# An attention and expert kernel on one core: value weights of all batches made in the first three steps, and the loop over batches written out

### What is the reference?

```python
mod = (_silu(c) @ wmod).reshape(8, 6, 1, 256)
sa, ca, ga, sb, cb, gb = (mod[:, i] for i in range(6))
ga = sign(ga) * maximum(abs(ga), 0.25)          # gb likewise; sign(0) = 1
h = layernorm(x) * (1 + ca) + sa
x = x + ga * attn(h)                            # below
h = layernorm(x) * (1 + cb) + sb
x = x + gb * experts(h)                         # top 4 of 32

# attn, for each batch and head, chunks of 128 rows
q, k, v = h @ Wq + bq, normalise(h @ Wk + bk), h @ Wv + bv
alpha, beta = sigmoid(h @ Walpha + balpha), softplus(h @ Wbeta + bbeta)
cla = cumsum(log(alpha + 1e-6))                 # within the chunk
y = ((q @ k.T) * beta * tril(exp(cla - cla.T))) @ v + exp(cla) * (q @ state)
state = state * exp(cla_end) + v.T @ (k * beta * exp(cla_end - cla))
```

### What does the change do?

The gated weights of batches 2 to 5 get memory of their own, in the last part of `gu_sb`, which is loaded in step 6; batches 0, 1, 6 and 7 keep the two buffers. The gate rows of batches 2 to 7 are loaded in one broadcast transfer into the part of `gu_sb` before it, which is loaded in step 5. GpSimd makes the weights of batches 1, 2 and 3 in step 0, of 4 and 5 in step 1, and of 6 and 7 in step 2. Later loads of `fmod` bring only the gated bias, half as many bytes. The hardware loop over steps 2 to 5 becomes straight code on every engine.

```diff
+        spare = gu_sb[:, GU_CUTS[GU_PARTS - 1]:E, :].rearrange("p e f -> p (e f)")
+        wvb_more = view(spare, 0, 4, KT, D + 4)
+        spare2 = gu_sb[:, GU_CUTS[GU_PARTS - 2]:GU_CUTS[GU_PARTS - 1], :].rearrange("p e f -> p (e f)")
+        ga_rows = view(spare2, 0, NB - 2, D)
+
+        def wvb_of(s):
+            return wvb_more[:, s - 2, :, :] if 2 <= s < 6 else wvb[:, s % 2, :, :]
...
         def steps(eng, body):
-            for s in (0, 1):
-                body(s, s // 2, s % 2, True, s >= 1, False, True)
-            with eng.Fori(1, NB // 2 - 1) as j:
-                for par in range(2):
-                    body(2 * j + par, j, par, True, True, True, True)
-            for s in (NB - 2, NB - 1):
-                body(s, s // 2, s % 2, True, True, True, s < NB - 1)
-            body(NB, NB // 2, 0, False, True, True, False)
+            for s in range(NB + 1):
+                body(s, s // 2, s % 2, s < NB, s >= 1, s >= 2, s < NB - 1)
...
-                def load_fmod(b):
-                    sp.dma_start(fmod[:, b % 2, :, :].rearrange("p a f -> p (a f)").unsqueeze(1),
-                                 mod_rows[b % NB:b % NB + 1, 0:2 * D].partition_broadcast(P))\
+                def load_fmod(b, first=1):
+                    sp.dma_start(fmod[:, b % 2, first:2, :].rearrange("p a f -> p (a f)").unsqueeze(1),
+                                 mod_rows[b:b + 1, first * D:2 * D].partition_broadcast(P))\
                         .then_inc(fmod_loaded[b % 2], 16)
...
                 load_x(2)
+                sp.dma_start(ga_rows[:, :, :], mod_rows[2:NB, 0:D].partition_broadcast(P)).then_inc(ga_loaded, 16)
...
                     sp.wait_ge(v_evac, NC * (s + 1))
-                    if s > 0:
-                        sp.wait_ge(wvb_ready, s + 1)
...
+                    if s == GU_PARTS - 1:
+                        sp.wait_ge(wvb_ready, NB)
                     if 1 <= s <= GU_PARTS:
                         load_gu(s - 1)
...
                 def step(s, j, par, f, a, r, n):
-                    if f and n:
-                        wait_apart(pool, (loaded, 16 * LOADS), (v_done, NC * s + 1), (fmod_loaded[1 - par], 16 * (j + 1 + par)))
-                        pool.tensor_tensor(wvb[:, 1 - par, :, 0:D], wv_sb[:, :, :],
-                                           fmod[:, 1 - par, 0:1, :].broadcast_to([P, KT, D]), ALU.mult)\
-                            .then_inc(wvb_ready, 1)
+                    if s == 0:
+                        wait_apart(pool, (loaded, 16 * LOADS), (fmod_loaded[1], 16), (wvb_ready, 1))
+                        make_wvb(1, fmod[:, 1, 0:1, :])
...
+                    if s < 3:
+                        later_wvb(s)
                     if r:
                         scatter_rows(s, par)
+
+                def make_wvb(b, row):
+                    pool.tensor_tensor(wvb_of(b)[:, :, 0:D], wv_sb[:, :, :], row.broadcast_to([P, KT, D]), ALU.mult)\
+                        .then_inc(wvb_ready, 1)
+
+                def later_wvb(s):
+                    if s == 0:
+                        pool.tensor_copy(wvb_more[:, :, :, D:D + 4],
+                                         wvb[:, 0:1, :, D:D + 4].broadcast_to([P, 4, KT, 4])).then_inc(wab_copied, 1)
+                        wait_apart(pool, (loaded, 16 * LOADS), (ga_loaded, 16))
+                    else:
+                        wait_apart(pool, (loaded, 16 * LOADS), (v_done, NC * s))
+                    for b in (2 * s + 2, 2 * s + 3):
+                        make_wvb(b, ga_rows[:, b - 2:b - 1, :])
...
                         pe.wait_ge(wvb_ready, s + 1)
+                        if s == 2:
+                            pe.wait_ge(wab_copied, 1)
...
-                                ins = pe.matmul(v_bank[c][:, 0:D + 4], hT[:, kt, c * P:(c + 1) * P], wvb[:, par, kt, :],
+                                ins = pe.matmul(v_bank[c][:, 0:D + 4], hT[:, kt, c * P:(c + 1) * P], wvb_of(s)[:, kt, :],
```

More of the change, by code:

```diff
@@ L375, in build @@
         table_spread = sem("table_spread")
+        ga_loaded = sem("ga_loaded")
+        wab_copied = sem("wab_copied")
         fmod_loaded = [sem(f"fmod_loaded{i}") for i in range(2)]
@@ L717, in _ @@
                 sp.wait_ge(mod_stored, 16)
-                load_fmod(0)
-                load_fmod(1)
+                load_fmod(0, 0)
+                load_fmod(1, 0)
                 sp.wait_ge(rows8_ready, 1)
```

### What does the profiler show before the change?

One profiled execution on the slowest core, in us unless ns is written; L12 is line 12 of the kernel. 1 busy time (PEld: TensorE's weight loads), 2 busy tenths in 40 slices (PEclk: granted clock), 3 DMA queues, 4 the chain that ended last, 5 costly groups with the idle time before them and its releaser, 6 DMA issues.

```text
span 539.6 us, 12306 instructions
## 1 busy us (share of the span) xinstructions
PE 452.3 (84%) x2716; PEld 361.8 (67%) x2717; DVE 391.6 (73%) x1460; ACT 297.8 (55%) x951; POOL 329.7 (61%) x330
## 2 busy tenths in 40 slices
PE   3969998987888989654879999599999999999930
PEld 2547666756566757443768988498887778888820
DVE  3546789878898988888588655255557778888797
ACT  1264667755858584624656555266655555555630
POOL 2003203787487887567677777777777766666660
PEclk9999999998999999968789999799999999999975
DMA  8299040717152522396347668466679998996866
GB/s 259 78 276 240 10 142 2 274 61 235 63 207 102 177 89 93 113 241 189 101 150 201 182 195 271 143 187 199 193 249 284 324 311 280 294 275 184 257 205 224
DMA packets 60960, 102.03 MB, mean 189 GB/s; under 512 B 10987, under 2 KB 44792, under 8 KB 60464
## 3 DMA queue, kind: packets, MB, share of 16 engines
q1 hardware_dynamic: 37920, 49.86, 32.9%
q0 software_dynamic: 13888, 33.85, 17.1%
q10 hardware_dynamic: 9104, 17.83, 10.9%
HBM read 59.21 MB, written 46.47 MB: 196 GB/s over the span
## 4 chain that ended last, share of the span: by engine, by line
PE 51%; DVE 18%; DMA 11%; issue 7%; ACT 6%; POOL 5%; POOLq 0%; DVEq 0%; SPq 0%; ACTq 0%
PE bank L645 16%; PE bank L658 10%; DMA shared<-routed_rows 8%; PE bank L636 5%; PE bank L1060 4%; POOL routed_rows L824 3%; ACT shared L917 3%; PE bank L654 3%; PE bank L1093 2%; PE bank L1040 2%; DVE stats L1503 2%; DVE shared L1272 2%; PE bank L1020 2%; DMA x_all<-in_x 1%; PE bank L1048 1%
## 5 line engine op out<-in xcount | busy, mean ns | idle before, releaser
L495 POOL DMA_INDIRECT weighted_rows<-shared x144 | 144.9, 1006 | 57.3 <-issue 37.1
L824 POOL DMA_INDIRECT routed_rows<-rows_mem,slot_u x128 | 131.6, 1028 | 42.3 <-issue 41.4
L645 PE MATMUL bank<-gu_sb,shared 128*128 x640 | 136.2, 336 | 3.3 <-DVE shared L513 2.4
L645 PEld LDWEIGHTS bank<-gu_sb,shared 128*128 128x128 f32 x640 | 102.6, 194 | 7.4 <-issue 6.1
L658 PE MATMUL bank<-shared 96*128 x320 | 98.8, 391 | 0.0
L589 ACT ACTIVATE shared<-bank 128x96 f32<-128x96 f32 x160 | 40.1, 250 | 80.9 <-PE bank L645 74.0
L513 DVE COPY shared<-bank 128x256 f32<-128x256 f32 x160 | 67.4, 421 | 22.8 <-PE bank L636 21.8
L599 ACT ACTIVATE shared<-bank,shared 128x256 f32<-128x256 f32 x144 | 68.1, 473 | 21.9 <-PE bank L658 7.3
L525 DVE TENSOR_TENSOR shared<-bank,shared 128x96 f32<-128x96 f32 x160 | 41.1, 257 | 53.7 <-ACT shared L589 49.9
L636 PE MATMUL bank<-ident,shared 128*128 128x128 f32 x320 | 63.7, 281 | 2.7 <-DMA shared<-routed_rows 2.6
L1060 PE MATMUL bank<-shared 128*128 128x512 f32 x128 | 60.3, 596 | 0.0
(11 more groups left out here) (209 smaller groups left out, 791.4 us busy)
## 6 DMA issues: line engine op xcount, KB each, us to landing
shared<-routed_rows SPq DMA_DIRECT2D x160, 129.0 KB
rows_mem<-weighted_rows ACTq DMA_DIRECT2D x24, 512.0 KB, 5.6
routed_rows<-rows_mem SPq DMA_DIRECT2D x1, 4128.0 KB, 24.7
x_all<-in_x SPq DMA_DIRECT2D x8, 512.0 KB, 6.5
out<-rows_mem ACTq DMA_DIRECT2D x32, 128.0 KB
rows_mem<-weighted_rows SPq DMA_DIRECT2D x8, 512.0 KB, 3.9
gu_sb<-in_gu SPq DMA_DIRECT2D x4, 960.0 KB, 9.9
shared<-in_dw SPq DMA_DIRECT2D x2, 1536.0 KB, 12.8
```

What stands on the lines that cost most here:

```text
L495: pool.indirect_dma_start(out=weighted, out_offset=bass.IndirectOffsetOnAxis(ap=dest[:, at:at + 1].bitcast(U32), axis=0), in_=(ye if at == ...
L645: ins = pe.matmul(bank[2 + p1][:, 0:2 * I], xeT[:, p1, kt, :], gu_sb[:, bass.ds(known[q - 1 + FETCH], 1), kt * 2 * I:(kt + 1) * 2 * I] .re ...
L824: pool.indirect_dma_start(out=routed, out_offset=bass.IndirectOffsetOnAxis(ap=slot_u[:, par, u:u + 1], axis=0), in_=rows[:, par, c, k, :], ...
```

### What were the times without the change?

| | |
|---|---|
| median time of 3 runs | 547.56 us (545.62 to 553.16) |
| the profiled execution's own time | 542.23 us |
| its span | 539.6 us |
| TensorE busy | 452.3 us, 84% |
| VectorE busy | 391.6 us, 73% |
| GpSimd busy | 329.7 us, 61% |
| ScalarE busy | 297.8 us, 55% |
| mean granted TensorE clock | 0.95 |
| chain that ended last, by engine | TensorE 51%, VectorE 18%, DMA 11%, issue 7%, ScalarE 6%, GpSimd 5% |

### What was predicted before the run?

The batch stage, about the first 240 us, was taken as a chain of TensorE, VectorE and ScalarE handing work on in turn. Savings 4.8 + 2.7 + 1 = 8.5 us, less about 1.5, gave 540.5 us, between 533 and 548.

### Did it help?

The edit saved 1.3% of the run time.

The changed kernel took 539.21 us (median of 4 runs, 536.2 to 540.73) against 547.7 us before (median of 4, 545.62 to 553.16). The ratio is 0.987 with a 95% interval of 0.9834 to 0.9906: 7.1 us of 547.7, between 5.1 and 9.1 us. It is faster, and by less than 2%.

What follows compares the result with a forecast made beforehand.

Steps and rivals of the forecast that it cites:

- The wait for the value weights: Batch stage: TensorE's three waits for GpSimd's multiply of the next batch's value weights should vanish, saving 4.8 us.
- absorption: Batch stage: engines behind the value matmuls absorb about 1.5 us of the earlier start, taken off the savings.
- The jump: Loop over pairs of batches: its one jump back, where VectorE stood 2.68 us, goes; 2.7 us saved.
- Loop entry, exit and registers: Loop over pairs of batches: its entry, exit and register work may give another 1 us, an estimate.
- The added multiplies: First three steps: four more GpSimd multiplies, 5.1 us at 1.28 us each, expected to cost nothing on the chain.
- Fetching of straight code: Four steps formerly in the loop: straight code stalls 2.7 us each, 10.8 us, giving about 551 us; no separate chance given.

### Why was the prediction right, and which of its terms were mis-sized?

The forecast was 540.5 us with a range of 533 to 548, and the time is 539.21 us. The main cause of the gain is that the loop's jump back is gone, and the second that the value matmuls no longer wait for GpSimd. Straight code alone took 541.18 us against 546.38 us (ratio 0.9915); early weights with the loop kept on TensorE, VectorE and ScalarE took 542.03 us (0.9918); both together have 0.987. The two single gains add up to 9.1 us where both together gave 7.1, and the intervals, about 2 us to either side, allow that. They are too wide to tell by the times alone what the early weights add to straight code. The traces tell it: from the first value matmul of batch 0 to that of batch 7 the kernel before took 177.39 us, straight code alone 172.97 us with 5.4 us of waits for GpSimd's multiply, and both together 169.68 us with none.

*The wait for the value weights, put at 4.8 us.* It vanished, as forecast. The steps that had ended in such waits became shorter by 1.11, 1.38 and 1.02 us, 3.5 us for 4.8 us of waiting. The 1.5 us that the forecast took off for absorption was the right size.

*The jump, put at 2.7 us.* This is the term that was mis-sized. The step that holds it went from 31.10 to 26.00 us, 5.1 us. By the timeline three things lay in it. Here are TensorE's first matmul behind VectorE's work and the transposes of the keys in that step, in the kernel before and then in the changed one; the step's first value matmul began at 114.87 and at 116.07 us:

```profile
123.56 1.19 PE L1040 MATMUL bank<-shared 128*128 128x128 f32 x4 [2.78 <-DVE shared L1326]
...
130.53 1.04 PE L1124 MATMUL bank<-ident,shared 128*128 128x128 f32 x8
```

```profile
122.94 0.71 PE L1058 MATMUL bank<-shared 128*128 128x128 f32 x4 [0.96 <-DVE shared L1346]
...
128.33 1.04 PE L1144 MATMUL bank<-ident,shared 128*128 128x128 f32 x8
```

VectorE's stop delayed TensorE by 1.8 us (8.69 us into the step instead of 6.87). TensorE had then stood 2.78 us, and the clock that it was granted fell to the lower level of 1.2 GHz for a part of the next stretch, a mean of 0.81 of full speed from 125 to 130 us; in a second execution, where it had stood 3.06 us, the mean was 0.50, the lower level throughout. This cost 1.6 us in the first (by the transposes the lag is 3.4 us) and 3.0 us in the second. In the changed kernel TensorE stood 0.96 us there and kept 1.00. The length of a stop alone does not tell that the clock falls: a stop of 2.83 us ahead of the matmul at 36.47 us, in the first trace of the kernel before, was followed by 1.00. Last, the shifted step brought GpSimd's multiply onto VectorE's normalising of the next batch, 1.7 us in the first execution. In the windows of the kernel before, in its first and second trace (granted clock ahead of the DMA share):

```profile
125.00:130.00 5.00, 5.00 (x27) 3.86 (x27) 3.64 (x10) 2.26 (x6) 3.78 (x5) 0.81 0.92 306
```

```profile
125.00:130.00 5.00, 5.00 (x15) 2.93 (x13) 2.57 (x7) 1.61 (x5) 3.78 (x5) 0.50 0.99 299
```

And in its first timeline, the four normalising instructions beside the multiply, then the same four in the changed kernel:

```profile
139.16 3.20 DVE L1272 TENSOR_SCALAR shared<-x_all,mv,rs_y 128x256 f32 x4
...
140.28 1.28 POOL L797 TENSOR_TENSOR shared<-shared 128x512 f32<-128x512 f32 x1
```

```profile
136.97 1.48 DVE L1292 TENSOR_SCALAR shared<-x_all,mv,rs_y 128x256 f32<-128x256 f32 x4
```

The first two pieces are shown by putting the loop back on VectorE alone: the step grew from 26.00 to 30.08 us, with VectorE idle 2.40 us and a granted clock of 0.66 behind it, and the time from 539.21 to 542.39 us. The third is read from overlaps: four instructions that take 1.4 to 1.5 us in every other step took 3.20 us here, and 2.25 us in a second execution, where the multiply ran from 140.66 us and they started at 140.84. In the two kernels that jump on VectorE and make the weights early, no multiply lies there, and the four took 1.38 and 1.39 us. The Trainium skill, SBUF — State Buffer, section Who interferes with whom, says of the port pair that VectorE shares with GpSimd that, where both need it, whoever issues first has it for the whole instruction and the other fully blocks. The second execution agrees: the first of the four ended at 142.12 us, and the multiply at 141.96. In the first execution one of the four took 2.19 us and ended 0.16 us after the multiply as well, but it had begun 0.75 us before it, so the multiply's 1.28 us does not account for all of the 1.7 us. The Trainium skill, Runtime: NRT & Kernel Launch, section Instruction fetch mechanics, says that a taken branch out of the fetched window stalls the engine on a fetch; VectorE's 2.4 to 3.0 us at the jump, at that place in all traces of kernels that loop on it and in none that are written out, agree with that in kind. In each of these four stops the trace also has one transfer of 8 KB of instructions, begun 2.0 us before VectorE's next vector instruction (at 118.16 us for 120.18 in the first). Straight code has such transfers too, without a stop of VectorE (at 116.23 us with straight code alone), and which engine one feeds is not recorded: that the stop is a fetch is likely, and not shown.

*Loop entry, exit and registers, put at 1 us.* No such gain can be seen. In the two steps ahead of the loop both kernels take the same time, and what the later steps gave belongs to the waits and the jump.

*The added multiplies, put at no cost.* They did cost a little: step 2 grew from 25.79 to 26.66 us. The pair of multiplies of step 1 now runs into VectorE's small work of step 2. In the timeline after:

```profile
68.12 2.50 POOL L821 TENSOR_TENSOR gu_sb<-shared,gu_sb 128x512 f32<-128x512 f32 x2
...
69.45 1.20 DVE L1258 TENSOR_TENSOR rs_t<-rs_t,rs_in 128x4 f32<-128x4 f32 x1
```

Before, that 4-element instruction took 0.16 us, and it lies on the chain. Step 3, beside which the last pair runs, took 26.63 us, 0.6 us more than the steps behind it; one such small instruction took 0.71 us there instead of 0.15. The first value matmul also starts 1.4 us later than before; in three traces of kernels with early weights it starts at 23.66 to 24.40 us, in three of kernels without at 22.76 to 22.99. In the changed kernel 1.0 us of this is a later load of the first batch, which VectorE waited for until 10.34 us instead of 9.33; but with the loop on VectorE alone that wait ended at 8.74 us and the first value matmul was late all the same. What delays it there was not found.

*Fetching of straight code, the rival at 551 us.* It does not show: the written-out steps ran at 26.00 us, evenly, and no wait of VectorE on "issue" is left at their starts.

So the two savings were there as forecast, but that the total came so near is luck, because errors offset each other: the jump gave 2.4 us more than its term, and the loop's 1 us and the free multiplies were not there. By steps 0 to 6 the books close: 1.11 + 5.10 + 1.38 + 1.02 - 0.87 = 7.7 us, and 177.39 - 169.68 is 7.7 us. The 1.4 us of the later start are not in this sum, and no term of the forecast stood for them.

### What carries over to other kernels?

Price a stall by the step that holds it, compared with its neighbours, and not by its own idle time: a stop of one engine for 2.7 us made a step 5.1 us longer, since it let TensorE's clock fall and moved two engines' work onto each other. When several engines share a loop, look for the one on whose jump the others wait, and test it by putting the loop back on that engine alone. Before the spans of two traces are compared, learn from a second trace of the same kernel which stages repeat (here the batch stage, within 0.9 us) and which do not (here the expert stage, 4.3 us apart).

### What was not expected of the hardware?

A jump back of VectorE cost 2.4 to 3.0 us of idle time in four traces of three kernels, at the same place. A VectorE instruction over 4 elements per partition took 1.20 us instead of 0.16 while GpSimd ran its 1.25 us multiplies, and ended at 70.64 us, with the second of them (70.62): a small instruction too can be held until a multiply is over. TensorE's granted clock fell, in the same stretch of the same kernel, to a mean of 0.81 in one execution and 0.50 in another.
